# A counting row moved from SBUF to PSUM, and a product cut into four, in the attention phase of a graph kernel

### What is the reference?

```python
h = node_features @ W
s_src, s_tgt = h @ a[:d_out], h @ a[d_out:]
e = leaky_relu(s_src[src] + s_tgt[tgt], 0.2)
m = segment_max(e, tgt)
e_exp = exp(e - m[tgt])
attention = e_exp / segment_sum(e_exp, tgt)[tgt]
h_prime = segment_sum(h[src] * attention[:, None], tgt)
```

### What does the change do?

The counting row is written, as f32, into 128 free columns of PSUM bank 7 in place of a bf16 tile in SBUF, and the compares read it from there; a semaphore orders the write ahead of the first compare, and the first compare also waits for a TensorE result in the same bank. The product of 128 x 1024 elements becomes four instructions of 128 x 256, without waits between them.

```diff
-        count_to = sb("count_to", [P, P], bf16)
...
+        count_ps = bank[7][:, P:2 * P]
...
-                nc.vector.tensor_copy(count_to[:, :], count_i[:, :])
+                nc.vector.tensor_copy(count_ps, count_i[:, :]).then_inc(s_count, 1)
...
                         last = nc.vector.tensor_tensor(
-                            tile, count_to[:, 0:width].unsqueeze(1).broadcast_to([P, J, width]),
+                            tile, count_ps[:, 0:width].unsqueeze(1).broadcast_to([P, J, width]),
                             wide(number[:, columns], J, width), ALU.is_equal)
...
+                dve.wait_ge(s_count, 1)
                 dve.wait_ge(s_dsts, 3)
...
+                dve.wait_ge(s_bc, 1)
                 hot(0, 0)
...
-                        V(nc.vector.tensor_tensor(rows[b][:, :, 0:D], rows[b][:, :, 0:D],
-                                                  wide(expo[b][:, 1, :], J, D), ALU.mult))
+                        for k in range(0, J, J // 4):
+                            nc.vector.tensor_tensor(rows[b][:, k:k + J // 4, 0:D], rows[b][:, k:k + J // 4, 0:D],
+                                                    wide(expo[b][:, 1, k:k + J // 4], J // 4, D),
+                                                    ALU.mult).then_inc(s_weighted[b], 1)
+                        dve.wait_ge(s_weighted[b], t * 4 + 4)
```

More of the change, by code:

```diff
@@ L262, in build @@
         s_const = sem("s_const")
+        s_count = sem("s_count")
         s_dst, s_src, s_x = sem("s_dst"), sem("s_src"), sems("s_x")
@@ L495, in build @@
         s_hot = sems("s_hot")
+        s_weighted = sems("s_weighted")
         s_tp, s_tpc = sems("s_tp"), sems("s_tpc")
@@ L591, in turn @@
                 def turn(t, ahead=True):
-                    dve_steps.enter(t, 2 * (6 + J - 1), 0 if isinstance(t, int) and t == 0 else 1)
+                    dve_steps.enter(t, 2 * (5 + J - 1), 0 if isinstance(t, int) and t == 0 else 1)
                     for b in range(2):
```

### What did one profiled run look like?

The page is one execution under the profiler, slowest core; times in us unless marked ns, Lnnn a source line. Parts: engine busy times, 40 slices in busy tenths (PEclk is TensorE's granted clock), DMA queues, the critical chain, the costliest instruction groups (busy, mean ns, idle before and its releaser), DMA issues. The chain is left out here.

```text
span 5214.5 us, 48662 instructions
## 1 busy us (share of the span) xinstructions
PE 2373.8 (46%) x12038; PEld 1695.0 (33%) x12038; DVE 2506.7 (48%) x7242; ACT 1349.8 (26%) x2141; POOL 3426.2 (66%) x3445
## 2 busy tenths in 40 slices
PE   4334333334334433302444444444444444777757
PEld 3333333333333333301223323323223223222225
DVE  6666666666666666653111111111111112888864
ACT  3111111111110111112223223223223323666633
POOL 4777777777777777766777777777777775111153
PEclk8666666666666666656777777777777777555557
DMA  3111111111111111123544544454454454888842
GB/s 87 45 50 49 49 49 49 49 49 49 50 49 49 49 49 49 50 50 86 133 127 122 132 128 122 132 129 122 127 133 122 131 130 119 274 269 273 270 142 69
DMA packets 512846, 549.10 MB, mean 105 GB/s; under 512 B 291872, under 2 KB 392674, under 8 KB 500158
## 3 DMA queue, kind: packets, MB, share of 16 engines
q1 hardware_dynamic: 390158, 377.50, 23.8%
q0 software_dynamic: 122368, 171.39, 15.0%
q10 hardware_dynamic: 304, 0.03, 0.0%
HBM read 280.05 MB, written 268.62 MB: 105 GB/s over the span
## 5 line engine op out<-in xcount | busy, mean ns | idle before, releaser
L255 POOL DMA_INDIRECT work<-node_table,idx x1568 | 1652.1, 1054 | 561.1 <-issue 499.9
L255 POOL DMA_INDIRECT big<-h_table,idx x1568 | 1482.6, 946 | 552.8 <-issue 525.1
L672 PE MATMUL bank<-tgt_n,big 128*128 128x98 f32 x3136 | 626.0, 391 | 868.9 <-ACT big L552 868.9
L1076 DVE COPY work<-bank 128x512 f32<-128x512 f32 x196 | 126.2, 685 | 1651.1 <-PE bank L995 1651.1
L982 PE MATMUL bank<-ident,big 128*128 128x128 f32 x1568 | 327.9, 364 | 1266.2 <-DMA big<-h_table,idx 1266.2
L672 PEld LDWEIGHTS bank<-tgt_n,big 128*128 128x128 f32 x3136 | 609.5, 303 | 889.2 <-ACT big L552 889.2
L982 PEld LDWEIGHTS bank<-ident,big 128*128 128x128 f32 x1568 | 274.2, 196 | 1443.7 <-DMA big<-h_table,idx 730.4
L1029 ACT COPY big<-bank 128x512 f32<-128x512 f32 x392 | 236.8, 604 | 1191.7 <-PE bank L982 1186.4
L1211 DVE TENSOR_TENSOR_SCAN big<-bank,big 128x512 f32<-128x512 f32 x392 | 502.9, 1283 | 67.3 <-DVE big L1211 58.9
L558 ACT ACTIVATE expo<-expd 128x32 f32<-128x32 f32 x98 | 22.4, 229 | 1914.0 <-DVE expd L613 1914.0
L988 PE MATMUL bank<-big,w1a 128*128 128x512 f32 x784 | 497.9, 722 | 0.0
(11 more groups left out here) (217 smaller groups left out, 3007.7 us busy)
## 6 DMA issues: line engine op xcount, KB each, us to landing
z_store<-big SPq DMA_DIRECT2D x98, 1024.0 KB, 4.2
big<-z_store SPq DMA_DIRECT2D x196, 512.0 KB, 5.5
att_sums<-work SPq DMA_DIRECT2D x98, 528.0 KB, 3.1
mlp_rows<-work SPq DMA_DIRECT2D x98, 512.0 KB, 6.3
mlp_rows<-work POOLq DMA_DIRECT2D x98, 512.0 KB, 5.4
big<-in_edge_attr_dram SPq DMA_DIRECT2D x97, 512.0 KB
work<-node_table,idx POOLq DMA_INDIRECT x1568, 2.4
big<-h_table,idx POOLq DMA_INDIRECT x1568
```

The lines of the kernel that those rows point to most:

```text
L255: nc.gpsimd.indirect_dma_start(tile, None, table_, bass.IndirectOffsetOnAxis(ap=idx[b][:, i:i + 1], axis=0)).then_inc(signal, 16)
L672: last = nc.tensor.matmul(scores_of(j), hot_t[:, j * P:(j + 1) * P], tgt_n[:, :], start=True, stop=True)
```

### How long did it take before?

| | |
|---|---|
| median of 3 runs (lowest to highest) | 5224.59 us (5219.54 to 5231.43) |
| span of the profiled execution | 5214.5 us |
| first and last chunk whose rows VectorE takes up | 92.6 us, 2217.6 us |
| GpSimd busy, 800 to 1400 us | 459.27 us, 440 instructions |
| VectorE busy, 800 to 1400 us | 388.88 us |
| TensorE busy, 800 to 1400 us | 238.60 us |
| VectorE idle until a chunk's rows land, 500 to 2000 us | 445.7 us over 68 chunks |

### What was predicted before the run?

The prediction took GpSimd's gathers to bound the attention phase: 5224.6 us, less 147 for the long gathers beside the compares, plus 10 for gathers caught by the product, gives 5088 us, range 5068 to 5125.

### Did it help?

The edit saved 3.2% of the run time.

The changed kernel takes 5055.86 us (median of 4 runs, 5054.83 to 5058.88) beside 5223.23 us of the kernel before (4 runs): a ratio of 0.9682, 95% interval 0.9668 to 0.9695.

A forecast was written before the change was run, and what follows sets the result against it.

The forecast's parts named there:

- GpSimd's issue of gathers bounds the attention phase: Attention phase, 500 to 2000 us: gathers' busy time and own issue pauses fill the window; none waits for VectorE.
- the two long gathers of each chunk: Gathers beside the two compares: 1.98 and 1.40 us become 0.94, saving 1.50 us a chunk, 147 us over 98 chunks.
- the forecast's 0.46 us: Gather ending after the second compare: 1.40 us against a plain 0.94, its part of the 1.50 us a chunk.
- The term for the product: Product in four pieces may now catch a gather: 0.1 us a chunk given back, 10 us in all.
- the bound of 0.3 us: Most that one of the product's four pieces could hold a gather; the whole product could for up to 1.21 us.

### Why was the prediction wrong in size and right in direction?

The prediction held that GpSimd's issue of gathers bounds the attention phase, with VectorE off the path. It does, before and after: the gathers' busy time and their own pauses fill the whole 1500 us between 500 and 2000 us in both traces.

The prediction took off what the two long gathers of each chunk lose beside the compares, once the counting row lies in PSUM. No row of the kernel before has a compare that reads PSUM; the runs show that this term is real, and the main cause of the measured gain. With the row put back into SBUF and all else as changed the kernel took 5229.5 us as bf16 and 5229.6 us as f32, against 5055.9 us with the row in PSUM; the kernel before took 5218.3 us beside the runs with the row put back. Place, not type, decides here. In the trace 192 long gathers, which end 0.82 us after a compare's end, became none, while the compares kept their 2.28 and 1.78 us. In the chunks shown a gather took 1.98 us beside the first compare with both inputs in SBUF, and 0.94 us beside the same compare with one input in PSUM. What in a gather it is that waits was not tried by itself.

The step that failed is the size of this term: that the two long gathers lose 1.50 us in every chunk, over 98 chunks 147 us. It took one chunk for all. In the trace of the kernel before, the 96 gathers held by the first compare lost 118.9 us and the 96 held by the second 43.4 us: 162 us, 1.69 us a chunk. At the second compare it was the forecast's 0.46 us throughout. At the first the mean loss was 1.24 us where that one chunk showed 1.04, because 24 gathers took 2.6 to 3.1 us. They start early in the compare and wait for nearly all of it: 13 of them follow a pause of about 2.0 us that GpSimd makes every 112 gathers and start 0.35 to 0.45 us after the compare's start, and 11 start 0.04 to 0.12 us after it, where the gather of that one chunk started 1.12 us after it. In all, the gathers were busy for 153.8 us less, where the forecast had 147 - 10 = 137. The profile had the better figure in one line, the gathers' mean over 500 to 2000 us: 1049 ns against the plain 944, times 16 gathers and 98 chunks, is 165 us.

This term alone would have left the time just inside the range, at 5224.6 - 154 = 5071 us, but it used up what room the range had: its low end, 5068 us, lay only 10 us below the time before less 147 us. Some 15 us more, for which the forecast had no term and which are told at the end of this part, carried the measured 5055.9 us out of it.

The term for the product, 10 us given back by gathers that its pieces catch, was about right: 6.9 us in 37 gathers that it holds. The nearness is partly luck, since 0.1 us a chunk was a guess below the bound of 0.3 us. With the product whole and the row in PSUM the kernel took 5091.5 us, with 22.3 us of gathers held by the product. So the cut is worth something only behind the row's move: alone, with the row in SBUF, it made the kernel 11 us slower than the one before (5229.5 and 5218.3 us).

What the gathers don't account for is small and partly open. The spans of the two profiles differ by 157.2 us, 154.2 of them in this phase; the two medians differ by 167.4. These 10 us lie between the profiled runs and the medians. The profiled run of the kernel before, at 5214.5 us, lies below all the runs that its median was taken from, and that of the changed kernel (5058.9 us) is the slowest of its four. 25 later runs of the kernel before had a median of 5218.3 us and spread from 5209.5 to 5225.2, so some 10 us lie within what that kernel shows from run to run. About 5 us of the span come from a later stage that the change doesn't touch, a scan loop of VectorE; everything else outside the phase is some 2 us longer. Its group before, with the idle time ahead of it:

```profile
L1211 DVE TENSOR_TENSOR_SCAN big<-bank,big 128x512 f32<-128x512 f32 x392 | 502.9, 1283 | 67.3 <-DVE big L1211 58.9 <-DVE big L1203 0.8 <-ACT big L1145 0.4
```

and after:

```profile
L1219 DVE TENSOR_TENSOR_SCAN big<-bank,big 128x512 f32<-128x512 f32 x392 | 502.9, 1283 | 62.4 <-DVE big L1219 54.3 <-DVE big L1211 0.7 <-PE bank L1175 0.2
```

The scans are equal, the pauses between them are 4.9 us shorter. They are 67.3 us also with the product whole and the row in PSUM, and 62.4 us also with the row in SBUF and the product in four, so they go with the cut of the product, many stages earlier; the cause stays open.

### What carries over to other kernels?

Where GpSimd issues the DMAs that bound a phase, look for long ones among its issues and for what ends a fixed time before they do (here 0.82 us). Where that is a VectorE instruction with two SBUF inputs, as here, try one input in PSUM: here it freed the gathers (0.94 us in place of 1.98 and 1.40 in the chunks shown), and the compares kept their 2.28 and 1.78 us. Free all the instructions that stand close together, or leave it. With the product in four throughout, freeing the first of the two compares moved the wait to the second and saved 19 us (5229.5 to 5210.5 us); freeing both saved 174 (to 5055.9 us). Size such a loss from the mean of all the gathers against the plain one, not from one chunk: here the first compare cost the gather that it held anything from 0.9 to 2.1 us, by where in the compare the gather started.

### What did the runs show that was not expected?

In these traces a gather that was held ended 0.82 us (0.81 to 0.83) after the instruction that held it, whatever that instruction's length: after a compare of 2.28 us, one of 1.78 us and a product of 1.21 us alike. Since a plain one takes 0.94 us, a held one waits at about 0.12 us after its start; this is an estimate from these two numbers. A gather that was past that point ran on through a compare that started later: in the kernel before, 41 gathers started 0.13 us ahead of a first compare and took 0.94 to 0.95 us. This one started 0.13 us ahead of a compare of the kernel before, at 1015.65 us:

```profile
1015.52 0.94 POOL L255 DMA_INDIRECT work<-node_table,idx  x1 [0.31 <-issue]
```

So the 5.3 us of compares and product in a chunk cost GpSimd only 1.4 to 2.6 us, and what it loses depends on where the gathers stand in time. The chain of sums behind them, sixteen instructions of 0.29 us, has two SBUF inputs as well. The gathers that it makes longer also end 0.81 or 0.82 us after one of its instructions, but in the traces of the kernels before and after it costs a gather at most 0.05 us.

The traces show a held gather waiting for the end of VectorE's compare, in the kernel before for 0.9 to 2.1 us at the first compare and 0.44 to 0.46 us at the second. They do not show VectorE waiting for the end of a gather: the compare at 1015.65 us, begun while the gather above ran, took its usual 2.28 us. In this trace a gather holds a compare only for a moment, and only when the two start together:

```profile
1190.77 2.34 DVE L569 TENSOR_TENSOR big<-count_to,dst_hi 128x2048 bf16<-128x2048 bf16 x1
1190.78 0.94 POOL L255 DMA_INDIRECT work<-node_table,idx  x1 [0.30 <-issue]
```

In the kernel before, a gather started within 0.03 us of the start of 23 first compares, and these took 2.30 to 2.35 us; the other 75 took 2.28 to 2.29. With the row in PSUM 24 first compares had a gather so near, and they took 2.28 us. So at these compares the wait goes both ways, by at most 0.07 us on VectorE's side, and it is gone on both sides once the row lies in PSUM.
